# Filler products on TensorE ahead of two waits in the first stage of a decoder layer

## The edit

Two constants and a helper are added. `warm(n)` issues n products of 128x128 by 128x128 into the bank `ps_pred`, which nothing reads before it is written again. Four stand ahead of `join_a`, seven behind `join_b`, at the end of each period's list on TensorE. Their operands are the constant `mean_w` and the first query weights.

```diff
+WARM_JOIN, WARM_CHAIN = 4, 7
...
+            def warm(n):
+
+                for _ in range(n):
+                    pe.matmul(ps_pred[:, 0, 0:2, :].rearrange("p j t -> p (j t)"), mean_w[:, :], wq[:, 0, 0:2 * C],
+                              start=True, stop=True)
+
...
                     elif i == JOIN_A:
+                        warm(WARM_JOIN)
                         join_a(u1, h1, last_in)
                     elif i == JOIN_B:
                         join_b(u1, h1)
+                warm(WARM_CHAIN)
```

## What the kernel has to compute

```python
pred = jnp.einsum('bhji,bhj->bhi', S, kn)
r = jnp.clip(v_t - pred, -CLIP, CLIP)
S = a_t[..., None] * S
kp = jnp.einsum('bhd,bhde->bhe', kn, S)
S = S + b_t[..., None, None] * kn[..., None] * (v_t - kp)[..., None, :]
...
R = R + g_t[..., None, None] * kn[..., None] * (r - kpR)[..., None, :]
o = einsum(S, q) + einsum(R, q)
```

## Baseline

| what | value |
|---|---|
| time, median of 3 (range) | 4384.28 us (4383.26 to 4384.35) |
| the profiled execution's own time | 4387.77 us |
| its span | 4386.0 us |
| granted TensorE clock, mean of the span | 0.952 |
| TensorE matmul busy | 3881.3 us (88%) |
| VectorE busy | 2634.3 us (60%) |
| ScalarE busy | 1800.3 us (41%) |

### Profiler output for the unedited kernel

The page is one execution under the profiler, slowest core; times in us unless marked ns, Lnnn a source line. Parts: engine busy times, 40 slices in busy tenths (PEclk is TensorE's granted clock), DMA queues, the critical chain, the costliest instruction groups (busy, mean ns, idle before and its releaser), DMA issues. The chain is left out here.

```text
span 4386.0 us, 121395 instructions
## 1 busy us (share of the span) xinstructions
PE 3881.3 (88%) x50142; PEld 2998.7 (68%) x50142; DVE 2634.3 (60%) x6119; ACT 1800.3 (41%) x4131; POOL 416.7 (9%) x793
## 2 busy tenths in 40 slices
PE   5898898898898898898898885999999998899996
PEld 4777777777777777787777775666666666466653
DVE  4777777777777777777777773444545552322224
ACT  3444444444444444444444431455555553122214
POOL 0010010010010010010010010000000000500004
PEclk8999999999999999999999997999999997999998
DMA  1000000000000000000000001200000003211113
GB/s 66 5 10 2 9 10 2 9 10 2 9 10 2 9 10 2 9 10 2 9 10 2 7 7 61 90 20 17 19 12 19 19 19 158 98 40 45 46 47 103
DMA packets 71468, 113.93 MB, mean 26 GB/s; under 512 B 7552, under 2 KB 59392, under 8 KB 68992
## 3 DMA queue, kind: packets, MB, share of 16 engines
q1 hardware_dynamic: 64896, 90.39, 6.0%
q0 software_dynamic: 6144, 16.79, 1.2%
HBM read 67.57 MB, written 39.58 MB: 24 GB/s over the span
## 5 line engine op out<-in xcount | busy, mean ns | idle before, releaser
L1175 POOL COPY XB<-gram 32x128 f32<-32x128 f32 (+1 forms) x640 | 287.9, 450 | 2326.1 <-DVE gram L954 2093.1
L1454 ACT ACTIVATE x_sc<-x_sc,x_mx 128x256 f32<-128x256 f32 x512 | 253.7, 497 | 277.5 <-DVE x_mx L1522 277.5
L989 DVE TENSOR_TENSOR XB<-XB,tmp 128x31 f32<-128x31 f32 (+15 forms) x992 | 340.4, 343 | 34.1
L986 DVE TENSOR_TENSOR tmp<-NB,XB 128x31 f32<-128x31 f32 (+15 forms) x992 | 338.9, 342 | 29.7
L1522 DVE CUSTOM_DVE_ANT_0 x_sc<-x_ps_s,x_am 128x256 f32<-128x256 f32 x512 | 186.4, 421 | 266.4 <-PE x_ps_s L1367 266.4
L427 PE MATMUL ps_out<-gram,w_sb 64*64 64x64 f32 x2048 | 254.4, 224 | 0.0
L426 PE MATMUL ps_out<-gram,u_sb 64*64 64x64 f32 x2048 | 254.3, 225 | 0.0
L424 PE MATMUL ps_out<-big,st 64*64 64x64 f32 x1536 | 232.3, 248 | 16.7 <-issue 16.1
L319 PE MATMUL pj<-big,kc 64*64 64x192 f32 x2048 | 211.5, 333 | 25.4 <-ACT sp L665 9.4
L425 PE MATMUL ps_out<-big,st 64*64 64x64 f32 x1536 | 221.2, 226 | 0.0
L2070 DVE COPY f_xtok<-f_ps_o 128x256 f32<-128x256 f32 x71 | 30.1, 425 | 313.4 <-PE f_ps_o L1822 313.4
(11 more groups left out here) (256 smaller groups left out, 9582.1 us busy)
## 6 DMA issues: line engine op xcount, KB each, us to landing
xd_scratch<-x_zeros SPq DMA_DIRECT2D x1, 9088.0 KB, 38.8
f_xtok<-xd_scratch SPq DMA_DIRECT2D x71, 128.0 KB, 2.2
yd_scratch<-f_xtok SPq DMA_DIRECT2D x71, 128.0 KB, 1.7
xin<-in_xT SPq DMA_DIRECT2D x16, 256.0 KB, 3.2
y<-in_xT SPq DMA_DIRECT2D x16, 256.0 KB, 3.0
x_scratch<-x SPq DMA_DIRECT2D x16, 256.0 KB, 2.9
x_x<-x_scratch SPq DMA_DIRECT2D x16, 256.0 KB, 3.1
x_cx<-in_ctxT SPq DMA_DIRECT2D x16, 256.0 KB, 3.1
```

The costliest lines, as they stand in the source:

```text
L986: dve.tensor_tensor(t, NB[:, s + 1:HALF, s:s + 1].to_broadcast([P, n, m]), XB[:, s:s + 1, 0:m].to_broadcast([P, n, m]), ALU.mult).then_inc ...
L989: dve.tensor_tensor(XB[:, s + 1:HALF, 0:m], XB[:, s + 1:HALF, 0:m], t, ALU.subtract).then_inc(inv, 1)
L1175: pool.tensor_copy(dv[rows, s, cs, :, :], G[h][rows, s, cs, :, half * HALF:half * HALF + HALF]).then_inc(S["diag"], 1)
L1454: act.activation(sc[:, h % SB, qt, :], sc[:, h % SB, qt, :], ACT.Exp, scale=-1.0, bias=mx[:, h % SB, qt:qt + 1], accum_out=sums[:, h % SB, ...
```

## Expected

TensorE was taken to bound each of the first stage's 31 periods between waits on the vector engines. Clock regained, -34 us, plus filler delays of 10 and 12 us gave -12 us, so 4372 us, range 4335 to 4405 us.

## Timing with the edit

The edit hardly moved the run time (+0.24%).

| what | before | after |
|---|---|---|
| time, median of 22 (range) | 4389.37 us (4381.36 to 4393.87) | 4398.18 us (4377.69 to 4414.01) |
| ratio, 95% interval | | 1.0024 (1.0014 to 1.0034) |
| the profiled execution's own time | 4387.77 us | 4386.91 us |
| its span | 4386.0 us | 4385.2 us |

The change made the kernel 0.24% slower, about 10 us (the medians lie 8.8 us apart). That is inside the predicted range of 4335 to 4405 us, but on the other side of the kernel before. The profiled execution of after is one of the quicker ones, 11 us under its median, so its trace shows where time went and came from, but not the median's balance: over the 22 runs the mean granted clock was 0.958 in the quickest and 0.946 in the slowest.

A forecast was written before the change was run, and what follows sets the result against it.

The forecast's parts named there:

- What was at stake: First stage, products running slow after TensorE's idle gaps at the join and period's end: at most some 58 us to gain.
- The seven fillers at the branch: At the loop's branch, half of the seven fillers' time delays the next product: 0.9 us x 14 = +12 us.
- The seven at the other ends: At the 17 period ends waiting for ScalarE, the seven take 0.6 us too long: about +10 us.
- The clock given back: First stage: fillers halve the remaining idle time, so half or somewhat more of the clock loss goes: 34 us gained.
- The four at the join: Ahead of the join's first product, four fillers take 1.0 us and fit in the 2.1 us VectorE wait, costing nothing.
- the sum's base: Whole kernel: the starting time to which -34 + 10 + 12 = -12 us was applied, giving 4372 us.
- The other side: Branch starts only after the fillers, idle stays, clock still drops: 4409 us; chance of slower by over 0.2%: 0.27.

## Review

### Why the prediction was wrong

It said 4372 us, faster; measured were 4398.18 us against 4389.37 us, slower by 0.24% (0.14 to 0.34). The main cause is one that the prediction had no term for. With 44 instructions that do no array work, no fillers, and the joins moved in the same way, the kernel took 4417.16 us, 1.0059 of before (1.0044 to 1.0073), some 26 us more. The fillers then give back most of it.

- **What was at stake.** It took the half clock behind the idle times of the period's end for the loss, at most 58 us. The kind of loss is borne out: the gate projection, behind the recurrence's first product, takes 3.72 us where the clock holds and 4.7 to 5.6 us where it doesn't. The size is a little high: its 30 us for that projection come from the mean of records that overlap; its busy time, 137.5 us, is 26 us over 30 projections of 3.72 us.
- **The seven fillers at the branch, +12 us.** It took half of their 1.8 us as overlapped with the branch and 0.9 us each as delay. From the start of the join's last part to the recurrence's first product the time did grow by 0.84 us at 13 branches, 11 us, but mostly not for that reason: with 44 idle instructions and no fillers it grew by 0.94 us, from 6.01 to 6.95 us. In the trace that first product starts 1.9 us behind the end of an instruction packet. The packet takes 1.14 us in the mean before, 1.72 us with the whole change and 1.98 us with the idle instructions, and it starts 2.96, 3.19 and 2.98 us behind the start of the join's last part. So of the 0.84 us some 0.2 us are a later start, as with the fillers, and 0.6 us the slower packet. The size was right and the mechanism wrong.
- **The seven at the other ends, +10 us.** In the profiles the 17 ends between the first and the last grew from a mean of 3.27 us to 3.91 us, 10.8 us. This held.
- **The clock given back, -34 us.** Against the kernel before it fell short: the profile after has 15 us less of slow products. Against the moved program it was met: with the joins in the same places, the seven fillers took the kernel from 1.0059 to 1.0007 of before, 23 us net of their delay at the other ends, 34 us with those 11 us added back. But part of that is a loss which the moved program had first made: the gate projection's busy time is 137.5 us before, 153.3 us with idle instructions alone and 132.6 us with the seven. The whole change against the kernel with idle instructions alone is -0.35%, about -15 us, where the prediction's sum is -12 us; that the two agree is partly luck, as the terms don't. The idle time at the branch, which was to be halved, fell by a quarter, from 3.77 to 2.84 us.
- **The four at the join.** They were to fit into the wait at no cost and to help the clock of the second query projection, which follows the join's first part. They fit in, but no help shows: at the whole change's positions for the joins, with no other fillers, the kernel took 1.0064 with the four and 1.0059 without them. Beside the seven it took 1.0024 with the four and 1.0007 without, 7 us more, with intervals that just overlap. In the traces that projection ran slow in 14 of 30 periods before and in 11 after, 14 with idle instructions alone, 16 with the four and 9 with the seven.
- **The step that failed** is the sum's base: adding instructions was put at nothing. The sum subtracted from 4384 us as if the rest of the kernel stayed as it was. The base had moved to about 4410 us (1.0059 of 4384); from there, -15 us ends above 4384.
- **The other side.** Its strongest way to slower was a branch that starts only when the fillers are done.
How strong the effect of the positions can be is shown by the kernel before with 16 idle instructions ahead of the join's first product and nothing else: 4466.74 us, 1.0171 (1.0154 to 1.0188). There TensorE stops at 24 joins for 1.3 us in the mean, in the loop always ahead of an instruction that is 200 modulo 256 of its program. With the four fillers alone, at the same positions, it was 1.0203. Anyone who had tested the change in parts would have taken those 2% for the fillers' cost.

What stays open: The packets show that TensorE goes on 1.2 to 1.6 us behind the end of an instruction packet at the stops in the join, and 1.9 to 2.0 us behind one at the branch, in the mean of each kernel without such stops in its loop. When a packet is asked for isn't in any trace; that this happens when the block before it is entered would fit both, and is argued. The kernel with the seven fillers and 16 idle instructions has its branch and loop start 28 instructions further on than the one with 44 idle instructions, since the 28 stand at the period's start there; how much of the 23 us, and of the 15 us, comes from that is not shown, and no run has the whole change's branch without fillers. Of the 26 us of the moved program, the branch is 12 us (0.94 us at 13 branches); the rest lies with slower products, of which the gate projection alone was busy 16 us longer, and why the clock fell more often there is not shown.

### What to carry to other kernels

Where an engine's program is long and its instructions short, a few added instructions change when the next block of the program arrives, and that can outweigh what they are for. Judge such a change against the same kernel with as many idle instructions in the same places, and before taking a part out to see its cost, check that the rest doesn't move. Idle time that ends in "issue" on TensorE is a sign; look where it stands in the program, modulo 256, and whether an instruction packet ends 1 to 3 us before the engine goes on. The seven fillers at the period's end were worth their time once the rest was held in place, and more by the clock at the ends without a branch than at the branch; the four ahead of the dense run of small products were not.

### What the runs showed of the hardware

- A run of small products can use up the program faster than it comes: 256 instructions of 32x32 products ran in 2.21 us, and where they filled a block TensorE then stood idle for 0.6 to 1.8 us, 1.2 to 1.4 us in the mean of each of four kernels. An instruction packet of 16.4 KB took 0.9 to 1.5 us there.
- Two instruction packets in flight at once are slower: the one behind the loop's branch took 1.14 us in the mean where it was alone (13 of 13 branches of the kernel before) and 1.98 us where another was still being moved (12 of 13 with 44 idle instructions).
- The loop's branch leaves TensorE idle for 3.77 us in the mean where it stands 229 instructions into its block, and for 4.72 us where it stands 77 in; the loop's body is 5603 and 5691 instructions. The Trainium skill, "Advanced Engine Details and Errata", Control Flow Timing, gives a compare-and-branch about 108 ns; by that the branch itself is a small part of what was measured here, and the measurement decides.
- Over 22 executions each the spread was 12.5 us before and 36 us after, and followed the clock: 0.958 at 4377.69 us, 0.946 at 4414.01 us. In a later series the kernel before itself spread over 20.9 us in 17 executions (0.955 at 4381.89 us, 0.942 at 4402.82 us), so how much of the 36 us is the fillers' is not settled.
